# Products with V and the turned maxima in 64-row halves beside the projections, in a banded-attention and feed-forward kernel

## The diff under test

`PV` and `mT` are cut into a lower half (rows 0 to 63) and an upper half (rows 64 to 127), which add up in PSUM: 40 products of 64 rows for each head in place of 20 of 128. Two lanes, one for each half of the rows, are laid out for each unit with a weight for every item (1 for a half product of 512 columns, 0.64 for five of `PV`, 0.13 for a half of `mT`), and `fill` sorts the items by their place in the lane into the unit's five slots of equal weight. `S` starts one slot sooner from unit 8 on, and `mT` and `mc` come sooner in the unit. The outputs of units 48 to 60 are dealt out again: before, units 56 and 58 had one and unit 60 none; after, units 52 to 60 have two each. The steps of the normalization on VectorE and ScalarE, the loads of W1 piece 5 and a few others are placed anew; the work of these engines is the same.

```diff
...
-BATCHES = [(2, 2), (4, 2), (6, 2)] + [(4 * g, 4) for g in range(2, NGRP)]
+BATCHES = [(t, 2) for t in range(FIRST, NKT, 2)]
...
-LATE = {60: [None], 61: H_EARLY[0:3], 62: H_EARLY[3:7], 63: H_EARLY[7:12]}
+LATE = {
+    48: [("q", 7, 3), ("v", 32, 0), ("k", 7, 4)],
+    49: [("q", 7, 4), ("v", 33, 0), ("k", 7, 5)],
+    50: [("q", 7, 5), ("v", 34, 0), ("k", 7, 6)],
+    51: [("q", 7, 6), ("v", 35, 0), ("k", 7, 7)],
+    52: [("q", 7, 7), ("k", 8, 0)],
+    53: [("q8", 0), ("k", 8, 1)],
+    54: [("k", 8, 2), ("v", 32, 1)],
+    55: [("q8", 2), ("k", 8, 3)],
+    56: [("k", 8, 4), ("v", 33, 1)],
+    57: [("q8", 4), ("k", 8, 5)],
+    58: [("k", 8, 6), ("v", 34, 1)],
+    59: [("q8", 6), ("v", 35, 1)],
+    60: [("k", 8, 7), ("h", 0, H_EARLY[0])],
+    61: [("h", 0, ci) for ci in H_EARLY[1:4]],
+    62: [("h", 0, ci) for ci in H_EARLY[4:8]],
+    63: [("h", 0, ci) for ci in H_EARLY[8:12]],
+}
 
 
 def outputs(n):
     if n in EARLY:
         return EARLY[n]
     if n in LATE:
-        return [ci and ("h", 0, ci) for ci in LATE[n]]
-    out = []
-    g, c = divmod(n + 3, 8)
-    if g + 1 < NGRP - 1:
-        out.append(("q", g + 1, c))
-    elif c % 2 == 0:
-        out.append(("q8", c))
-    g, i = divmod(n, 8)
-    if g + 2 < NGRP:
-        out.append(("v", 4 * (g + 2) + i // 2, i % 2))
-    g, c = divmod(n + 4, 8)
-    out.append(("k", g + 1, c))
-    return out
+        return LATE[n]
+    gq, cq = divmod(n + 3, 8)
+    gv, i = divmod(n, 8)
+    gk, ck = divmod(n + 4, 8)
+    return [("q", gq + 1, cq), ("v", 4 * (gv + 2) + i // 2, i % 2), ("k", gk + 1, ck)]
...
+STEADY = 7
+
+
+def halves(name):
+    return 2 if name[0] in ("kq0", "q8") else 1
+
+
+def lanes(n, k0):
+    names = outputs(n)
+    low, high = [], []
+    for k in range(k0, k0 + len(names)):
+        for e8 in range(8):
+            new, old = halves(STREAM[k]), halves(STREAM[k - 1]) if k else 1
+            low.append([(1 / new, ("l", k, e8, i)) for i in range(new)])
+            high.append([(1 / old, k and ("h", k - 1, e8, i)) for i in range(old)])
+    pairs = len(low)
+    u = n - 1
+    if n >= STEADY:
+        at_a, at_m, at_b = 0, round(0.4 * (pairs + 5) - 2.5), round(0.63 * (pairs + 5) - 2.5)
+    else:
+        at_a, at_b = round(0.2 * (pairs + 5)), round(0.61 * (pairs + 5) - 2.5)
+        at_m = at_b + 4
+    low_extra, high_extra = {}, {}
+    for hd, at in ((0, at_a), (1, at_b)):
+        if u >= 0:
+            low_extra.setdefault(at, []).extend((0.64, ("vl", u, hd, qi)) for qi in range(4))
+            high_extra.setdefault(min(at + 3, pairs), []).extend((0.64, ("vh", u, hd, qi)) for qi in range(4))
+    if n + 1 < NU:
+        low_extra.setdefault(at_m, []).append((0.13, ("ml", n + 1)))
+        high_extra.setdefault(min(at_m + 1, pairs), []).append((0.13, ("mh", n + 1)))
+    full = []
+    for lane, extra in ((low, low_extra), (high, high_extra)):
+        seq = []
+        for i in range(pairs + 1):
+            seq += extra.get(i, []) + (lane[i] if i < pairs else [])
+        full.append(seq)
+    return full
...
+def fill():
+    where, ends = {}, {}
+    k0 = 0
     for n in range(-1, NU):
-        m = len(outputs(n))
-        steps = STEPS[m] if n >= 0 else [[(5 - m + i, "after", ALL)] for i in range(m)]
-        for step in steps:
-            for offset, side, parts in step:
-                where[side].setdefault(5 * n + offset, []).extend(("pj", k, part) for part in parts)
-                ends[k] = 5 * n + offset
-            k += 1
-    return where["before"], where["after"], ends
+        slots, s0 = (5, 5 * n + 1) if n >= 0 else (7, -7)
+        full = lanes(n, k0)
+        k0 += len(outputs(n))
+        total = max(sum(cost for cost, _ in seq) for seq in full)
+        timed = []
+        for lane, seq in enumerate(full):
+            at = 0
+            for cost, item in seq:
+                if item:
+                    timed.append((at, lane, item))
+                at += cost
+        for at, lane, item in sorted(timed, key=lambda x: (x[0], x[1])):
+            s = s0 + min(slots - 1, int(at * slots / total))
+            where.setdefault(s, []).append(item)
+            if item[0] == "h":
+                ends[item[1]] = s
+    return where, ends
...
-PREP_SLOT = (4, 6, 7, 8, 9, 10, 12, 13, 15)
+PREP_SLOT = (3, 5, 7, 8, 10, 13, 15, 17, 18)
...
-        u, p = divmod(s + 7, 5)
-        if u < NU:
-            order.append(("S", u, p))
-        order += before.get(s, [])
+        for u in range(NU):
+            p = s - 5 * u + (8 if u >= STEADY + 1 else 7)
+            if 0 <= p < 5:
+                order.append(("S", u, p))
         u, p = divmod(s, 5)
         if 0 <= u < NU:
             order.append(("T", u, p))
-        u, p = divmod(s - 7, 5)
-        if u >= 0 and p == 0:
-            order.append(("PV", u, 0))
-        if u >= 0 and p == 1:
-            order.append(("cx", u, 0))
-        if u >= -2 and p == 2:
-            if u >= 0:
-                order.append(("PV", u, 1))
-            if u + 2 < NU:
-                order.append(("mT", u + 2))
-        if u >= 0 and p == 3:
-            order.append(("cx", u, 1))
-        order += after.get(s, []) + taken[s] + extra[s]
-        if p == 2 and 0 <= u + 2 < NU:
-            order.append(("mc", u + 2))
-    flush = [("pj", len(STREAM) - 1, part) for part in range(4)]
-    return order + [("PV", NU - 1, 0), ("cx", NU - 1, 0)] + flush + [("ev", STREAM[-2]), ("PV", NU - 1, 1),
-                                                                       ("cx", NU - 1, 1)]
+        order += where.get(s, [])
+        order += taken[s]
+        n, offset = divmod(s - 1, 5)
+        offset += 1
+        steady = n >= STEADY
+        if n >= 1 and offset == (2 if steady else 3):
+            order.append(("cx", n - 1, 0))
+        if n + 1 < NU and n >= -1 and offset == (3 if steady else 4):
+            order.append(("mc", n + 1))
+        if n >= 1 and offset == 5 and n < NU:
+            order.append(("cx", n - 1, 1))
+        order += extra[s]
+    tail = [("h", len(STREAM) - 2, e8, 0) for e8 in range(8)]
+    return order + [("PV", NU - 1, 0), ("cx", NU - 1, 0)] + tail + [("ev", STREAM[-2]), ("PV", NU - 1, 1),
+                                                                      ("cx", NU - 1, 1)]
...
-            elif kind == "mT":
+            elif kind in ("ml", "mh"):
                 u = it[1]
-                mm = pe.matmul(ps_m, mh[u % 2][:], ident[:], start=True, stop=True)
-                mm._wait_ge(s_mh, 2 * u + 2).then_inc(s_mt, 1)
+                rows = slice(0, 64) if kind == "ml" else slice(64, 128)
+                if u >= 2:
+                    hold(s_cx, 2 * u - 3)
+                if 2 <= u <= STEADY:
+                    hold(s_PV, 2 * u - 2)
+                mm = pe.matmul(ps_m[:, rows], mh[u % 2][rows, :], ident[rows, rows],
+                               start=(kind == "ml"), stop=(kind == "mh"))
+                if kind == "ml":
+                    mm._wait_ge(s_mh, 2 * u + 2).then_inc(s_mtl, 1)
+                else:
+                    mm._wait_ge(s_mtl, u + 1).then_inc(s_mt, 1)
...
+            elif kind in ("vl", "vh"):
+                u, hd, qi = it[1], it[2], it[3]
+                g, j = divmod(u, 8)
+                head = 2 * j + hd
+                rows = slice(0, 64) if kind == "vl" else slice(64, 128)
+                if kind == "vl" and qi == 0:
+                    if hd == 0:
+                        hold(s_jv, max(emptied[("v", t, j // 4)][1] for t in range(max(FIRST, 4 * g), 4 * g + 8)))
+                    if 2 * u + hd > 0:
+                        hold(s_cx, 2 * u + hd)
+                    if hd == 1 and u + 1 >= STEADY and u + 2 < NU:
+                        hold(s_mc, u + 3)
+                for t in range(first_key(g, qi), qi + 5):
+                    col = (2 * PAIR_OF[t] + hd) * 512 + 128 * qi
+                    vs = (4 * g + t) % VRING * VW + 65 * head
+                    opens = qi == 0 and t == first_key(g, 0)
+                    mm = pe.matmul(ps_V[:, 65 * qi:65 * qi + 65], pT[u % 2][rows, col:col + 128],
+                                   v_sb[rows, vs:vs + 65], start=(kind == "vl" and opens),
+                                   stop=(kind == "vh" and qi == 3 and t == 7))
+                    if opens and kind == "vl" and hd == 0:
+                        mm._wait_ge(s_mk, 5 * (u + 1))
+                    if opens and kind == "vh":
+                        mm._wait_ge(s_pvl, 2 * u + hd + 1)
+                if qi == 3:
+                    mm.then_inc(s_pvl if kind == "vl" else s_PV, 1)
...
-            elif kind == "pj":
-                k, part = it[1], it[2]
-                new, old = STREAM[k], STREAM[k - 1] if k else None
-                if part == 0 and new:
-                    await_inputs(new)
-                    hold(*emptied[names[use[new] - 3]])
-                for e8 in (2 * part, 2 * part + 1):
-                    low = operands(new, e8, slice(0, 64)) if new else []
```

(114 more changed lines are left out.)

## What the kernel has to compute

```python
x = x + _layernorm(attn(_layernorm(x)))          # 16 heads of 64, |i - j| <= 256
x = x + _layernorm(ffn(_layernorm(x)))           # 1024 -> 4096 -> 1024, relu
...
q = split_heads((h @ Wq.T + bq) * scale); k = split_heads(h @ Wk.T + bk); v = split_heads(h @ Wv.T + bv)
scores = jnp.where(valid, jnp.einsum('bhcqd,bhckd->bhcqk', qc, kc), -jnp.inf)
out = jnp.einsum('bhcqk,bhckd->bhcqd', jax.nn.softmax(scores, axis=-1), vc)
```

## The kernel as it stood

| what | value |
|---|---|
| time, median of 3 (range) | 1652.05 us (1651.32 to 1656.15) |
| profiled execution, its own time | 1649.81 us |
| span of its slowest core, core 5 | 1648.0 us |
| PE, DVE, ACT, POOL busy | 1578.3 (96%), 932.2 (57%), 673.2 (41%), 403.2 us (24%) |
| chain that ended last | PE 88%, DVE 5%, issue 3% |
| PE busy at 60 to 110, 110 to 210 us | 43.94 of 50, 92.90 of 100 us |
| PE busy at 210 to 610 us | 390.67 of 400 us |
| PE busy at 610 to 660, 660 to 710, 710 to 760 us | 47.21, 41.30, 46.54 of 50 us |
| granted clock at 710 to 760 us; at 210 to 710 us | 0.97; 1.00 |
| PE busy after 1000 us | 640.85 of 648 us |

### Profiler output for the unedited kernel

How to read it: one execution, slowest core, us unless ns; L and a number is a source line. 1 busy time by engine, 2 the same in 40 slices (tenths; PEclk the granted TensorE clock), 3 DMA queues, 4 the chain that set the end, 5 groups by cost and what they waited for, 6 DMA issues and landing times.

```text
span 1648.0 us, 34810 instructions; the slowest of 8 cores (1640.0 to 1648.0 us)
## 1 busy us (share of the span) xinstructions
PE 1578.3 (96%) x14928; PEld 831.3 (50%) x14928; DVE 932.2 (57%) x1562; ACT 673.2 (41%) x965; POOL 403.2 (24%) x586
## 2 busy tenths in 40 slices
PE   5899999999999999889899999999999999999998
PEld 3565565555556655555344444444444444444443
DVE  4656888787888888883435345244353353443223
ACT  4454675767676766664213213122132131231211
POOL 2233555555555555684000000000000000000000
PEclk9999999999999999999999999999999999999999
DMA  9540586867667422666833423425234243341102
GB/s 199 104 110 21 117 129 89 112 110 128 95 109 112 79 60 72 165 196 194 229 100 103 128 76 116 116 90 141 74 106 120 71 128 103 102 110 66 43 5 86
DMA packets 142760, 177.68 MB, mean 108 GB/s; under 512 B 70288, under 2 KB 103312, under 8 KB 141840
## 3 DMA queue, kind: packets, MB, share of 16 engines
q1 hardware_dynamic: 126384, 135.61, 30.8%
q0 software_dynamic: 16224, 39.85, 14.4%
HBM read 132.44 MB, written 67.11 MB: 121 GB/s over the span
## 4 chain that ended last, share of the span: by engine, by line
PE 88%; DVE 5%; issue 3%; DMA 2%; ACT 2%; SPq 0%; POOL 0%; DVEq 0%; ACTq 0%; POOLq 0%
PE ps L745 26%; PE ps L717 25%; PE ps L696 21%; PE ps L635 4%; PE ps L604 4%; PE ps L664 3%; PE ps L647 3%; DVE neg_sb L819 1%; DVE st_sb L797 1%; PE ps L735 1%; DMA cl_sb<-ctx 1%; DMA xe_sb<-x 1%; ACT pT_sb L949 1%; DVE v_sb L849 1%; DVE neg_sb L822 1%
## 5 line engine op out<-in xcount | busy, mean ns | idle before, releaser
L717 PE MATMUL ps<-x2T_sb,w_sb 128*128 128x512 bf16 x1952 | 425.5, 381 | 5.3 <-DVE hb_sb L865 5.3
L949 ACT ACTIVATE pT_sb<-ps 128x1024 bf16<-128x1024 f32 x320 | 327.2, 1022 | 192.7 <-PE ps L647 191.9
L1041 POOL TENSOR_TENSOR pT_sb<-pT_sb,masks_sb 128x512 bf16<-128x512 bf16 (+1 forms) x320 | 308.2, 963 | 238.0 <-ACT pT_sb L949 237.3
L819 DVE TENSOR_REDUCE neg_sb<-ps 128x2 f32<-128x1024 f32 (+2 forms) x256 | 305.7, 1194 | 88.7 <-PE ps L604 88.6
L717 PEld LDWEIGHTS ps<-x2T_sb,w_sb 128*128 128x128 bf16 x1952 | 191.5, 98 | 237.7 <-DVE hb_sb L865 5.8
L696 PE MATMUL ps<-xnT_sb,wk_sb 64*128 64x512 bf16 (+1 forms) x1104 | 258.5, 372 | 3.5 <-DVE v_sb L849 3.5
L696 PE MATMUL ps<-xnT_sb,wq_sb 64*128 64x512 bf16 (+1 forms) x1104 | 252.7, 357 | 2.2 <-DVE v_sb L849 1.2
L696 PE MATMUL ps<-wv_sb,xnT_sb 64*128 64x512 bf16 x1088 | 253.5, 378 | 0.0
L745 PE MATMUL ps<-w2a_sb,hb_sb 128*128 128x512 bf16 x992 | 219.2, 379 | 0.0
L881 DVE TENSOR_TENSOR f_sb<-ps,b_sb 128x1024 f32<-128x1024 f32 x31 | 38.0, 1225 | 290.7 <-PE ps L745 290.7
L745 PEld LDWEIGHTS ps<-w2a_sb,hb_sb 128*128 128x128 bf16 x992 | 97.0, 98 | 117.1
(11 more groups left out here) (94 smaller groups left out, 1522.2 us busy)
## 6 DMA issues: line engine op xcount, KB each, us to landing
x_sb<-x SPq DMA_DIRECT2D x62, 512.0 KB, 4.7
ctx<-cx_sb SPq DMA_DIRECT2D x64, 256.0 KB, 3.2
cl_sb<-ctx SPq DMA_DIRECT2D x32, 512.0 KB, 4.1
x<-x_sb SPq DMA_DIRECT2D x32, 512.0 KB, 5.0
xo_sb<-x SPq DMA_DIRECT2D x32, 512.0 KB, 3.9
o<-f_sb SPq DMA_DIRECT2D x31, 512.0 KB, 2.9
w1b<-w POOLq DMA_DIRECT2D x32, 256.0 KB, 5.1
w2b<-w POOLq DMA_DIRECT2D x32, 256.0 KB, 5.3
```

The source lines that it names most:

```text
L717: mm = pe.matmul(ps_h[n % 4], w1[:, ci * 1024 + e8 * 128:ci * 1024 + e8 * 128 + 128], x2T[:, e8 * 512:e8 * 512 + 512], start=(e8 == 0), st ...
L819: v.reduce_max(nb[:, 2 * p:2 * p + 2], ps_S.rearrange("p (h k) -> p h k", h=2)[:, :, 0:n], axis=AX, negate=True)._wait_ge(s_S, pair_no(u, ...
L949: a.activation(pT[u % 2][:, 1024 * p:1024 * p + 1024], ps_T, ACT.Exp)._wait_ge(s_T, pair_no(u, p)).then_inc(s_ex, 1)
L1041: g.tensor_tensor(part, part, mask, op=ALU.mult)._wait_ge(s_ex, pair_no(u, p)).then_inc(s_mk, 1)
```

## Expected

The prediction took TensorE to bound the attention part. Savings of 7 + 7 + 4 + 6 = 24 us, less 2 us of new waits, gave 1652 - 22 = 1630 us, range 1608 to 1654 us.

## Timing with the edit

Slower: a run takes 2.4% more time than it did.

The changed kernel takes 1693.01 us (median of 4 runs) against 1652.13 us: ratio 1.0239, 95% interval 1.0225 to 1.0253. It is slower.

The account below looks back on a forecast made before the run.

Parts of the forecast that it names:

- The products with V in halves save 7 us net: TensorE, products with V and turning: halves save at best 13 us over 62 units, 7 us net after denser issue.
- The rival that was named: TensorE issue can't go below 31 ns a product: 31 us lost, about 1654 us, 1660 with waits; slower had chance 0.15.
- The wait for the copied maxima vanishes, 7 + 4 us: TensorE's waits go as scores come a slot sooner: 7.5 us in the steady stretch, some 4 us before 210 us.
- The end units give 6 us: Last units: VectorE's reductions hold TensorE for 9.1 us; outputs dealt out evenly remove about 6 us.
- 2 us come back as new waits: Whole new order: of the 24 us summed savings, 2 us return as new waits because the order is tighter.

## Afterwards

### Why the prediction was wrong

It said 1630 us, with a range of 1608 to 1654 us; the kernel took 1693.0 us by the median of its four runs, and 1692.1 us by the three that are compared below, 40 us more than before.

**The main cause.** The largest single part of the loss, 14 of the 40 us, is the order of the products on TensorE where one output of the projections follows another. Each output adds up a lower half (rows 0 to 63 of the array) and an upper half (rows 64 to 127), and the halves of two outputs run side by side, one in each lane. The new order puts the first upper half right behind that output's last lower half, and it has to wait for that one's semaphore: at two of the three changes of output in a unit (a pair of heads by 512 queries) it begins 0.26 us after its lane is free. No product behind it started while its semaphore was still to come, so where the waiting upper half stands ahead of the lower lane's next item, both lanes stand, and that item begins 0.40 us late. Rounding errors in the sort had put it there at 108 of 208 handoffs. With these ties rounded and nothing else changed, the lower lane's next item was on time at all 79 handoffs between 210 and 500 us (core 0), and the kernel took 1678.0 us, 14 us less. The kernel before, with nothing changed but its changes of output moved into the middle of slots, so that no scores stand between the two halves, took 1669.7 us, 17 us more. The Trainium skill, page "TensorE: Matmul & The Clock Gate", section "The mechanism", says that matmuls start in program order with no reordering. For a product whose semaphore is still to come the trace agrees: of the 312 upper halves with such a wait in the first 760 us one was overtaken, when the lower half that it waits for had started 1.0 us before. For one that waits only for its own lane it does not: one product in ten of the changed kernel starts before one of the other lane that stands ahead of it, and there the measurement decides.

**The rest of the 40 us.** 10 us are the halves of the products with V: with them whole, and none of the handoffs held by the upper half, the kernel took 1668.2 us against 1678.0 us with the ties rounded alone. The last 16 us stayed in that run. By its trace they are 8 us in units 0 to 8 (126.5 against 118.3 us), 17 us in units 8 to 48 (439.2 against 421.8 us), 7 us won back in the last units (154.8 against 161.5 us), 1 us more ahead of the units and 4 us less behind them.

- Of the 17 us, 7 are one late load of the input. Unit 43 takes 18.0 us with whole products and 18.3 us in the changed kernel, where the units beside it take 11.1 us; before, it took 10.8 us. Every core of the changed kernel waits for it once, 5.3 to 7.8 us on VectorE, and none did before. The new places of the statistics put the first use of the last tile into the slot in which it is loaded; before, they were 43 us apart. This was read from the traces and the program and not tried alone.
- The other 10 us are 0.25 us in each steady unit. In each of them the lower lane stands for 0.6 us, and the upper one for part of it, until the context of the first head is scaled, so that the turning of the maxima may begin; the kernel before had no such wait.
- The 8 us of the first units go with TensorE's wait for VectorE to empty a bank of an output to V: 12.5 us in ten waits between 40 and 210 us, in the changed kernel and with whole products alike, against 4.7 us in four before.

**Step by step.**

- "The products with V in halves save 7 us net": failed. The forecast took 28 ns of one lane for a half product and supposed that the other lane streams on beside it. A half product does take 29 ns, but so does each projection put between them, and in one order for both lanes the projection behind ten half products begins 0.32 us after the one before it, where its own stream is 0.22 us. The rival that was named, issue at 31 ns a product and a time of 1654 us, had the right mechanism, but its share is 10 us and not 31. (Its own terms give more: 0.3 us a head are 0.6 us a unit, not 0.5, and 37 us.) A whole product pays for the switch of the array too: the first of twenty begins 0.09 us after its lanes are free, and the first projection behind them 0.10 us. The Trainium skill, page "TensorE: Matmul & The Clock Gate", section "Back-to-back issue gap", has a gap of N/2.4 + 2.5 ns for products taken by themselves at the full clock; an estimate by it for 65 columns is 29.6 ns, and the trace agrees with 29.
- "The wait for the copied maxima vanishes, 7 + 4 us": the wait vanished from the list, but it was worth nothing, as other waits took its place. In the first units it is the one for a bank of an output to V, 8 us longer than before. In the steady units the maxima, to be turned sooner, had to be turned while VectorE scales the first head's context out of the same PSUM bank. In the run with ties rounded PE waits for that 32 times, 8.1 us, between 210 and 560 us. With the turning put back behind the products with V the wait moved to ScalarE's exponentials, 11.3 us, and the kernel took 1671.8 us, no less than 1668.2.
- "The end units give 6 us": the mechanism was right and hidden. With whole products with V, units 48 to 63 took 154.8 us against 161.5 us before, 6.7 us less. In the changed kernel as it stands they took 161.2 us. TensorE's waits for VectorE's reductions there fell from 9.1 us (610 to 765 us) to 2.5 us (610 to 810 us), and its granted clock was 1.00 from 610 to 810 us, where it had dipped to 0.97. Another dip, also 0.97, stands from 510 to 610 us, where the late load holds TensorE.
- "2 us come back as new waits": this is the term that failed most. The forecast won 24 us before it, and the kernel lost 40. The order at the handoffs, the late load, the emptying of banks in the first units and the wait for the scaled context are all waits that the sum did not have. The first is 14 us by a run; the others are some 7, 8 and 10 us by the traces. The forecast took the sum of work on TensorE and did not follow, product by product, which item waits for which in the new order.

What stays open: how much of the last 16 us each of the three, the late load, the first units' wait and the turning's wait, would give back if it alone were taken out. The one that was taken out, the turning's wait, gave back nothing. In the steady units the lone upper halves that still wait 0.2 us at a handoff are a part that no run set apart from the turning's wait.

### What to carry to other kernels

Where two half arrays work side by side and add into one result, the second half's first product waits for the first half's last one: put other work between them (0.22 to 0.26 us were missing here, so some 0.3 us, an estimate), and let the lane that doesn't wait stand first in the order. Sum up a plan for one engine not by work but by its order: each wait holds everything behind it, in both lanes. And a schedule that is sorted by sums of fractions needs its ties decided by rule; here rounding cost 14 us. Moving a first use forward moves its distance from its load too: one tile that was loaded in the slot of its first use cost 7 us.

### What the runs showed of the hardware

- A product of 64 rows and 65 columns takes 29 ns from start to start, like one of 128 rows, and a 512-column product put among such products takes 29 ns of their row, though it runs in the other rows. In contrast, pairs of 512-column products in the two halves start up to 43 ns apart at no cost: each half keeps its pace of 0.22 us.
- A switch between whole and half rows costs 0.1 us in each direction: in the kernel before (core 0), the first product with V begins 94 ns after its lanes are free, and the first projection behind these products 98 ns (medians).
- When the product at the head of TensorE's order has waited, a wait instruction behind it costs again, even though its condition has long been met: at 406.36 in the changed kernel one for a bank that VectorE had emptied 1.9 us before ran 0.20 us after the held product's weight load, and the product behind it started at 406.47. With the ties rounded, where the lower lane's product stands ahead of the waiting one, the same instruction cost nothing: the lower lane's next product was on time at all 79 handoffs between 210 and 500 us (core 0).
- Products of the two halves of the array can start out of the order of the program, as long as no semaphore is still to come: in the changed kernel some 1,750 of 17,464 products (core 0) start before one that stands ahead of them, half of them by 0.07 us or less and the most by 0.23 us; in the kernel before 64 do.
- PE was "98% busy" in both kernels in the steady stretch, at unit lengths of 10.5 us (mean) and 11.14 us. With half-array products, busy time is no measure of what is left to win.
